# Layer-norm averages, expansions, key-value products and first loads rearranged in a fused transformer layer

### What does this kernel compute?

```python
def _feature_map(x, rf):
    proj = jnp.einsum('bhnd,fd->bhnf', x, rf) / jnp.sqrt(jnp.float32(NUM_FEATURES))
    norm = jnp.linalg.norm(x, axis=-1, keepdims=True)
    return jnp.exp(proj - norm)
...
q_prime = _feature_map(q, random_features)
k_prime = _feature_map(k, random_features)
kv = jnp.einsum('bhnf,bhnd->bhfd', k_prime, v)
normalizer = jnp.einsum('bhnf,bhf->bhn', q_prime, k_prime.sum(axis=2))
out = jnp.einsum('bhnf,bhfd->bhnd', q_prime, kv)
out = out / (normalizer[..., None] + 1e-06)
...
x = x + _L0_attn_ref(_layernorm(x, axis=-1), ...)   # out @ w_out.T + b_out
x = x + _L0_ffn_ref(_layernorm(x, axis=-1), ...)    # relu(x @ W1 + b1) @ W2 + b2
```

### What was edited?

- `averages`: the rounded sums and their rest now stand in one tile, in separate rows of each 32-row group (`rest` is -1 or 0 by row), so each average is one matmul and not two.
- The square of the mean is taken by ScalarE ahead of the copy of the mean; VectorE's `mean_square` is gone.
- `key_value` multiplies only the 64x64 block of each head, into one PSUM bank (B0) and not two.
- `expand_four` uses banks B0, B1, D0, D1 and comes right after the query features (j = 6, and j = 0 of the next s); `query_norms` and `denom` come one group later. One of two squares of the second layer norm moves ahead, the other behind four products.
- The first half of the values' weights is loaded in two loads; the first four value groups take 256 columns and two blocks of tokens each. In chunk 1 sums and averages come one value group later, and its scaling is in quarters.

```diff
@@ TensorE
-                warm(14)
+                warm(12)
...
-                for i, bank in enumerate((D0, D1)):
-                    t.matmul(bank, avg[i][:], part[0][:], start=True, stop=False)
-                    m = t.matmul(bank, avg[i][:], part[1][:], start=False, stop=True)
-                    m.then_inc(S["pe_avg" if i == 0 else "pe_avq"], 1)
+                t.matmul(D0, avg[0][:], part[:], start=True, stop=True).then_inc(S["pe_avg"], 1)
+                t.matmul(D1, avg[1][:], part[:], start=True, stop=True).then_inc(S["pe_avq"], 1)
...
-                        elif dc % 4 == 0:
+                        elif c == 1 and dc % 2 == 0:
+                            t.wait_ge(S["dve_u"], u_done(0) + 1 + dc // 2)
+                        elif c > 1 and dc % 4 == 0:
...
-                t.wait_ge(S["act_v"], 8 * c + 8)
+                t.wait_ge(S["act_v"], 8 * c + 7)
                 for p in range(8):
+                    if p == 4:
+                        t.wait_ge(S["act_v"], 8 * c + 8)
                     for s4 in range(4):
-                        i = mm(PB[:, p * 128:(p + 1) * 128],
-                               v_c[:, s4 * D + p * 128:s4 * D + (p + 1) * 128],
-                               kp_c[:, s4 * D + p * 128:s4 * D + (p + 1) * 128], s4, 4)
+                        for a in range(2):
+                            o = s4 * D + p * 128
+                            f = o + 64 * (a ^ p % 2)
+                            i = mm(B0[64 * a:64 * a + 64, p * 64:(p + 1) * 64],
+                                   v_c[:, o + 64 * a:o + 64 * a + 64], kp_c[:, f:f + 64], s4, 4)
...
-                        elif k == 5:
+                        elif k == 6:
                             ln1_sums(1)
-                        elif k == 6:
+                        elif k == 7:
                             ln1_averages(1)
-                        else:
                             key_value(0)
...
                     if 1 <= s <= 4 and j % 2 == 0:
                         query_features(s - 1, j)
+                    if 2 <= s <= 4 and j == 6:
+                        expand_four(s - 2, 0)
+                    if 3 <= s <= 5 and j == 0:
+                        expand_four(s - 3, 1)
...
-                    if j == 0:
+                    if j == 1:
                         if 2 <= s <= 5:
                             denom(s - 2)
                         if 1 <= s <= 4:
...
-                    if 2 <= s <= 4 and j in (4, 6):
-                        expand_four(s - 2, (j - 4) // 2)
@@ ScalarE
                     s.wait_ge(S["pe_avg"], c)
+                    s.wait_ge(S["act_rstd"], c)
+                    s.activation(out=msq[:], in_=D0, func=AF.Square).then_inc(S["act_msq"], 1)
                     s.copy(out=Mt[c % 2][:], in_=D0).then_inc(S["act_mean"], 1)
@@ VectorE
-                v.tensor_sub(part[1][:], D0, part[0][:]).then_inc(S["dve_lo"], 1)
+                v.scalar_tensor_tensor(out=part[:], in0=high[:], scalar=rest[:, 0:1], in1=D0,
+                                       op0=OP.mult, op1=OP.add).then_inc(S["dve_lo"], 1)
...
+            variance(0)
             v.wait_ge(S["act_mean"], 1)
-            first_center(0)
-            first_center(1)
-            variance(0)
-            for dc in range(2, 6):
+            for dc in range(4):
                 first_center(dc)
...
-                if ln == 0:
-                    ln2_square(0)
-                    ln2_square(1)
                 for j in range(8):
+                    if 2 <= sl <= 4 and j == 6:
+
+                        for g in (2, 3, 0, 1):
+                            normalise(sl - 2, g, FOUR[g])
+                    if 3 <= sl <= 5 and j == 0:
+                        for g in (2, 3, 0, 1):
+                            normalise(sl - 3, 4 + g, FOUR[g])
+                        if ln == 0:
+                            ln2_square(1)
...
                         residual(sl - 4, j)
+                        if sl == 4 and j == 6:
+                            ln2_square(0)
@@ GpSimd
-            load(by_blocks(wvb[:, 0:4096], 4), blocks(wv, 0, 4), "d_wva")
-            load(by_blocks(wvb[:, 4096:8192], 4), blocks(wv, 1, 4), "d_wvb")
+            load(by_blocks(wvb[:, 0:2048], 2), blocks(wv, 0, 2), "d_wva")
+            load(by_blocks(wvb[:, 2048:4096], 2), blocks(wv, 1, 2), "d_wvb")
+            load(by_blocks(wvb[:, 4096:8192], 4), blocks(wv, 1, 4), "d_wvc")
```

More of the change, by code:

```diff
@@ L29 @@
            "pe_avg", "pe_avq")
-ACT_SEMS = ("act_mean", "act_m0", "act_lnv", "act_rstd", "act_k", "act_v", "act_nk", "act_nk2", "act_kp",
+ACT_SEMS = ("act_mean", "act_lnv", "act_rstd", "act_k", "act_v", "act_nk", "act_nk2", "act_kp",
             "act_q", "act_qt", "act_e1", "act_e2", "act_e3", "act_sc", "act_kvb", "act_rr",
@@ L33 @@
             "act_msq", "act_l2s", "act_l2q", "act_rl")
-DVE_SEMS = ("dve_init", "dve_zero", "dve_xsq", "dve_msq", "dve_var", "dve_sub", "dve_u", "dve_ksq",
+DVE_SEMS = ("dve_init", "dve_zero", "dve_xsq", "dve_var", "dve_sub", "dve_u", "dve_ksq",
             "dve_kpre", "dve_kvs", "dve_ssb", "dve_qsq", "dve_den", "dve_qn", "dve_m",
             "dve_x2", "dve_l2q", "dve_l2v", "dve_l2s", "dve_u2", "dve_acc", "dve_o", "dve_lo")
-DMA_SEMS = ("d_bias", "d_x0a", "d_x0b", "d_x0c", "d_x0d", "d_wka", "d_wkb", "d_wkc", "d_wkd", "d_obk", "d_obq", "d_rf", "d_wva", "d_wvb", "d_x1a", "d_x1b", "d_x1c", "d_x1d", "d_x2",
+DMA_SEMS = ("d_bias", "d_x0a", "d_x0b", "d_x0c", "d_x0d", "d_wka", "d_wkb", "d_wkc", "d_wkd", "d_obk", "d_obq", "d_rf", "d_wva", "d_wvb", "d_wvc", "d_x1a", "d_x1b", "d_x1c", "d_x1d", "d_x2",
             "d_x3", "d_expf", "d_wq", "d_wo", "d_xr0", "d_xr1", "d_xr2", "d_xr3", "d_w1a", "d_w1b",
@@ L85, in build_nc @@
         onec = sbuf("onec_bf", [128, 8], BF16)
-        sel = [sbuf(f"sel{i}", [128, 32], BF16) for i in range(2)]
+        rest = sbuf("rest", [128, 1], F32)
         avg = [sbuf(f"avg{i}", [128, 128], BF16) for i in range(2)]
-        part = [sbuf(f"part{i}", [128, C1], BF16) for i in range(2)]
+        high = sbuf("high", [128, C1], BF16)
+        part = sbuf("part", [128, C1], BF16)
         expfb = sbuf("expf_bf", [128, 1024], BF16)
         obqb = sbuf("obq_bf", [128, 128], BF16)
-        kvs = sbuf("KV_sb", [128, 1024], F32)
+        kvs = sbuf("KV_sb", [128, 512], F32)
         kvb = sbuf("KV_bf", [128, 1024], BF16)
@@ L151, in build_nc @@
         EXP = [B0, B1]
-        FOUR = [B0, B1, K0, K1]
+        FOUR = [B0, B1, D0, D1]
         def out_bank(c, j):
@@ L170, in u_done @@
         def u_done(c):
-            return 8 + 2 * c
+            return (8, 12, 14, 16)[c]
         LAST = ((0, 512), (512, 768), (768, 1024))
@@ L181, in value_part @@
             return (k % 4, k // 4) if c == 0 else (k // 2, k % 2)
-        N_TABLE = 15
-        N_INIT = 24
+        N_TABLE = 14
+        N_INIT = 19
         def pe_prog(t):
@@ L210, in ln1_first @@
                 i.then_inc(S["pe_ssq"], 1)
-                warm(14)
+                warm(12)
             def sums(x, x2):
[L215 to L219, removed]
+                for k in range(4):
+                    for g in range(4):
+                        src = (x if g < 2 else x2)(4 * (g % 2) + k)
+                        m = mm(D0[32 * g:32 * g + 32, :], ones[:, 0:32], src, k, 4)
                 return m
             def averages(n):
-                t.wait_ge(S["act_hi"], n)
                 t.wait_ge(S["dve_lo"], n)
-                for i, bank in enumerate((D0, D1)):
-                    t.matmul(bank, avg[i][:], part[0][:], start=True, stop=False)
-                    m = t.matmul(bank, avg[i][:], part[1][:], start=False, stop=True)
-                    m.then_inc(S["pe_avg" if i == 0 else "pe_avq"], 1)
+                t.matmul(D0, avg[0][:], part[:], start=True, stop=True).then_inc(S["pe_avg"], 1)
+                t.matmul(D1, avg[1][:], part[:], start=True, stop=True).then_inc(S["pe_avq"], 1)
             def ln1_sums(c):
@@ L266, in value_group @@
                 n = 8 * c + k
-                s4, r = value_part(c, k)
                 if n == 0:
                     t.wait_ge(S["d_wva"], 16)
+                elif n == 2:
+                    t.wait_ge(S["d_wvb"], 16)
                 elif n == 4:
-                    t.wait_ge(S["d_wvb"], 16)
+                    t.wait_ge(S["d_wvc"], 16)
                 if k >= 2:
@@ L275, in value_group, with tokens @@
                     t.wait_ge(S["dve_kvs"], c)
-                for dc in range(8):
-                    i = mm(EXP[k % 2],
-                           U[:, c * 4096 + dc * C1 + s4 * 128:c * 4096 + dc * C1 + (s4 + 1) * 128],
-                           wvb[:, r * 4096 + dc * 512:r * 4096 + (dc + 1) * 512], dc, 8)
+                def tokens(s4, dc):
+                    return U[:, c * 4096 + dc * C1 + s4 * 128:c * 4096 + dc * C1 + (s4 + 1) * 128]
+                if c == 0 and k < 4:
+                    for h in range(2):
+                        for dc in range(8):
```

(82 more changed lines are left out.)

### What did one profiled run look like?

The page is one execution under the profiler, slowest core; times in us unless marked ns, Lnnn a source line. Parts: engine busy times, 40 slices in busy tenths (PEclk is TensorE's granted clock), DMA queues, the critical chain, the costliest instruction groups (busy, mean ns, idle before and its releaser), DMA issues.

```text
span 748.6 us, 10128 instructions; the slowest of 8 cores (746.1 to 748.6 us)
## 1 busy us (share of the span) xinstructions
PE 731.2 (98%) x3968; PEld 333.2 (45%) x3968; DVE 248.3 (33%) x331; ACT 231.3 (31%) x338; POOL 26.2 (4%) x42
## 2 busy tenths in 40 slices
PE   6999999999999999999999999999999999999997
PEld 2454555553333344444444444444444444444443
DVE  4365645236345797133013013013013013023023
ACT  2353534345766567330220220210210210310310
POOL 5000000000000000000000000000000000000000
PEclk9999999999999999999999999999999999999999
DMA  8998003392400444400071700160800260714015
GB/s 119 160 167 140 2 1 113 43 220 77 113 1 1 57 57 57 57 0 1 3 89 22 113 0 1 15 94 5 112 1 1 28 86 2 111 57 165 5 69 156
DMA packets 20638, 47.21 MB, mean 63 GB/s; under 512 B 1648, under 2 KB 2032, under 8 KB 20592
## 3 DMA queue, kind: packets, MB, share of 16 engines
q0 software_dynamic: 15456, 29.76, 28.2%
q1 hardware_dynamic: 5136, 16.80, 7.3%
HBM read 67.92 MB, written 8.39 MB: 102 GB/s over the span
## 4 chain that ended last, share of the span: by engine, by line
PE 89%; DMA 4%; DVE 3%; issue 2%; ACT 1%; POOL 1%; DVEq 0%; ACTq 0%; POOLq 0%
PE PA L189 31%; PE PB L189 23%; PE PC L189 17%; PE PD L189 15%; DMA wv_bf<-wv 4%; PE PC L304 1%; PE PD L218 1%; PE PC L373 1%; DVE qt_sb L946 0%; POOL wk_bf L1143 0%; DVE M_bf L932 0%; ACT q_c L663 0%; ACT qt_sb L667 0%; PE PD L227 0%; POOL xst L1143 0%
## 5 line engine op out<-in xcount | busy, mean ns | idle before, releaser
L834 ACT ACTIVATE wq_bf<-PB,b_sb 128x1024 bf16<-128x1024 f32 x32 | 35.7, 1114 | 265.8 <-PE PB L189 265.8
L189 PE MATMUL PC<-wq_bf,qt_sb 128*128 128x512 bf16 x512 | 115.7, 379 | 1.1 <-DVE x_sb L1130 1.1
L189 PE MATMUL PB<-u,qt_sb 128*128 128x512 bf16 x512 | 115.7, 379 | 0.0
L189 PE MATMUL PA<-u,qt_sb 128*128 128x512 bf16 x512 | 115.7, 379 | 0.0
L189 PE MATMUL PD<-wq_bf,qt_sb 128*128 128x512 bf16 (+1 forms) x512 | 114.9, 377 | 0.0
L1130 DVE TENSOR_TENSOR x_sb<-x_sb,PC 128x1024 f32<-128x1024 f32 x24 | 29.3, 1221 | 189.8 <-PE PC L189 189.8
L189 PEld LDWEIGHTS PC<-wq_bf,qt_sb 128*128 128x128 bf16 x512 | 50.1, 98 | 61.7 <-issue 1.6
L189 PEld LDWEIGHTS PB<-u,qt_sb 128*128 128x128 bf16 x512 | 50.0, 98 | 60.6 <-issue 0.4
L189 PEld LDWEIGHTS PA<-u,qt_sb 128*128 128x128 bf16 x512 | 50.0, 98 | 60.5
L189 PEld LDWEIGHTS PD<-wq_bf,qt_sb 128*128 128x128 bf16 x512 | 50.2, 98 | 59.7
L189 PE MATMUL PA<-u,wk_bf 128*128 128x512 bf16 x256 | 58.0, 379 | 1.8 <-DVE u L1016 1.4
(11 more groups left out here) (126 smaller groups left out, 510.4 us busy)
## 6 DMA issues: line engine op xcount, KB each, us to landing
qt_sb<-w POOLq DMA_DIRECT2D x16, 1024.0 KB, 11.1
x_sb<-xs SPq DMA_DIRECT2D x4, 2048.0 KB, 11.3
outT<-ostg SPq DMA_DIRECT2D x15, 512.0 KB, 3.4
xst<-xs POOLq DMA_DIRECT2D x8, 256.0 KB, 21.1
wk_bf<-wk POOLq DMA_DIRECT2D x4, 512.0 KB, 16.6
wv_bf<-wv POOLq DMA_DIRECT2D x2, 1024.0 KB, 28.9
xst<-xs POOLq DMA_DIRECT2D x2, 1024.0 KB, 24.0
wq_bf<-wq POOLq DMA_DIRECT2D x1, 2048.0 KB, 45.0
```

Of the source, the lines that this page charges most:

```text
L189: return t.matmul(out, lhsT, rhs, start=k == 0, stop=k == n - 1)
L834: s.activation(out=h_sb[:, (n % 8) * 1024:(n % 8 + 1) * 1024], in_=ps[:], func=AF.Relu, bias=b1s[:, g * 4 + n % 4:g * 4 + n % 4 + 1]).then ...
```

### How fast was the old version?

| what | value |
|---|---|
| median of 3 runs (lowest to highest) | 749.95 us (749.74 to 750.2) |
| the profiled execution's time | 750.19 us |
| its span, slowest core (all: 746.1 to 748.6) | 748.6 us |
| TensorE (PE) busy | 731.2 us, 98% |
| VectorE (DVE) busy | 248.3 us, 33% |
| ScalarE (ACT) busy | 231.3 us, 31% |
| mean DMA rate | 63 GB/s |
| granted TensorE clock, slowest core | 1.0 |

### What was predicted before the run?

The prediction took TensorE, busy in 98% of the span, as the bound: its stream and the waits in it. Its terms, -2.6 - 1.9 - 0.6 + 0.9 - 0.6 + 0.6 - 0.4 = -4.6 us, gave 745.3 us, between 742.8 and 747.6.

### Faster or slower?

Run time went up by 0.94%.

The changed kernel takes 757.11 us (median of 6 runs, 756.02 to 759.24) beside 750.12 us for the kernel before: a ratio of 1.0094, 95% interval 1.0077 to 1.0112. It is slower by 7 us, where 745.3 us was forecast. The profiled execution's spans go from 747.6 us (core 2) to 756.1 us (core 6), those of before from 746.1 to 748.6 us.

The account below looks back on a forecast made before the run.

Parts of the forecast that it names:

- The key-value products in halves: Key-value products: 128 matmuls take 7.8 us; twice as many 64x64 halves side by side should take slightly less, -0.6 us.
- The strongest way to slower: 256 small key-value matmuls not side by side, 61 ns each: +7.8 us, about 754 us; slower by over 0.2%: chance 0.03.
- The expansions: TensorE's waits around the expansions, 1.0 us for exponentials and 0.9 us for normalised products, go with new banks: -1.9 us.
- the fourth output part: At its start VectorE has more products and a square ahead of the second square, which TensorE's sums need: +0.9 us.
- the switch of tile shape: Expansions next to the query features: the switch may be paid once, an estimated -0.6 us.
- The averages: Layer norms: the 14 matmuls for the second part go; in six of seven norms, in a full stream, -2.6 us.
- Chunk 1: Seventh layer norm: averages one value group later, less TensorE work covers VectorE's centring and scaling, keys start later: +0.6 us.
- the first keys: First layer norm and values' first weights return 0.4 us at most, as VectorE's sixteen passes still set these keys.

### Why was the prediction wrong?

The main cause: TensorE ran out of instructions. The smaller key-value products pass so quickly that a block of 256 instructions that holds such a burst, with the key sums behind it, is used up before the next 16 KB have come. TensorE then stands still for 6.7 us in two gaps on the slowest core and works on at half clock for 3.4 and 2.8 us behind them, some 9.8 us in all as an estimate from these figures. With the 128-wide products put back and all else left as changed, the kernel took 749.9 us and not 757.1 us, though those products themselves are 3.0 us longer. With nothing added to the changed kernel but 64 fulfilled waits at the head of TensorE's program, which move the block ends, both gaps went and it took 751.0 us.

The Trainium skill, "Runtime: NRT & Kernel Launch", section "Instruction fetch mechanics", says that an engine's instructions come in blocks of 16 KiB, 256 of them, fetched on a queue of its own during the block before, and that the cost of a block's end is mostly hidden. The trace agrees with the blocks (34 packets of 16 KB, gaps 1280 records apart, five blocks). With the cost it agrees for most ends: of 34 on the slowest core, 32 show no gap of over 0.5 us without a releaser. The other two cost 1.45 and 5.24 us.

Point by point:

- *The key-value products in halves "should take slightly less: -0.6 us."* This step failed. The products gained more than that, 3.0 us, and the gain was the harm. The forecast let the time move only by what leaves TensorE's stream and by the waits in it, counted busy time by group, and put TensorE's supply of instructions at nothing; it did not ask how many instructions pass in how much time. A block with a burst in it held out 8.65 us on the slowest core (record 2491 at 157.1 us to the gap at 165.75 us), where the kernel before, with blocks counted from the same record, had used none between 27 and 312 us in less than 12.6 us. That is a risk and not a rule: another block of the changed kernel lasted 9.4 us without a gap, because the packet behind it started 0.4 us into it, and not 11.7 us.
- *The strongest way to slower: the small matmuls do not run side by side, 754 us.* The time came out on that side by another mechanism. 256 of them take 4.8 us, 19 ns each, so they do overlap.
- *Nothing in the sum stood for TensorE's clock.* The rows show 0.50, 1.2 GHz, from inside the gap of 5.24 us until 2.8 us behind it, with TensorE busy throughout those 2.8 us. Such a wait in a full stream cost more than its length.
- *The expansions: the two waits of 1.9 us go, and the fourth output part loses 0.9 us.* Right: no wait for the exponentials or, at the query features, for normalised products is left, and the new waits are 0.3 and 0.4 us. The further -0.6 us for paying the switch of tile shape once is a term that no run shows, one way or the other.
- *What was overlooked in the same move: the query norms one group later.* The folds, which multiply the output weights into the key-value products, are interleaved with the first of these groups. VectorE takes its work in order: it stood for 3.06 us at a query square that waits for the norms, the copy of the fold came behind that square, and TensorE waited 1.8 us for the copy. With the wide products put back, putting this one group back too took the kernel from 0.9994 to 0.9943 of the time before, 3.8 us. That is more than the wait, because behind it the clock was at 0.50 for 3.4 us on all eight cores, and eight matmuls took 3.43 us there, where the next eight took 1.90 us. In the changed kernel itself the wait is there too, but the clock fell behind it on one core of eight only, so there it cost little more than its length.
- *The averages: -2.6 us.* The 14 matmuls are gone as counted. With the wide key-value products and the early query norms put back, 746.65 us were measured (0.9943 of the time before), near the 745.9 us that the forecast sum gives without its key-value term. That bears out the sum of the other terms and no single one of them: some were off and partly cancelled, as the next point shows.
- *Chunk 1: +0.6 us.* The direction was right: the keys waited 1.9 us for u, the centred and scaled activations, and started 0.82 us later than before. The clock of 0.50 behind that wait was left out: it is there for 3.4 us on seven cores and 6.8 us on the eighth, where the kernel before shows none, and costs some 1.7 us by these figures. Against this the first keys started 1.07 us earlier than before (17.29 and 18.36 us on the slowest cores), where 0.4 us at most was forecast. Neither was run by itself.

What sets the gaps' size: with the 2 MB residual load held until after the last key sums, the larger gap fell from 5.24 to 1.13 us and the kernel took 752.6 us. The block of instructions travels on the same transfer engines, which that load kept 97% busy; the load put off the start of its packet, from 7.2 to 11.7 us into the block before, and did not stretch the packet, which took 0.9 us.

What stays open: why the block for the smaller gap, where the transfer engines were idle, was sent only at 94.9 us, 8.4 us after the block before it had begun, while three other packets of the first ten came within 1.1 us of that. What sets off a packet no run shows, nor why the same program meets a gap on one core and not on another. The small product alone in the kernel before showed its gap on three cores of eight and took 751.1 us, the time before to 0.1%; part of its gain went into a longer wait for u in chunk 1 (0.9 to 1.2 us, 0.3 to 0.5 us before).

### What carries over to other kernels?

Splitting matmuls into smaller ones multiplies instructions. Where a stretch of short ones is planned, count the instructions of any 256 in a row against the time that they last, and look in the trace for "issue" idle time inside a group without waits. Here two blocks used up in 8.7 and 9.7 us ended in a gap, and blocks of 9.4 and 6.8 us did not, so such a place is to be looked at and not counted as lost. Put no large load beside it. A burst can be cured by its place in the stream as well as by its size: the same work without the gaps took 6.1 us less. And a group that is moved moves, on every engine that waits for it, all that this engine has behind the wait in its order.

### What did the runs show of the hardware?

- Pairs of 128x64 matmuls beside each other, each with its own weight load, pass at 4.8 us / 256 = 19 ns each.
- A gap ended 2.2 to 2.7 us after the 16 KB packet of instructions had started (94.9 to 97.56 us, 168.8 to 170.99 us; the same on all six cores with both gaps).
- The granted clock also fell behind waits for other engines: to 0.50 for 3.4 us behind a wait of 1.83 us, where eight matmuls of 128x512 took 3.43 us and the next eight 1.90 us.
- With 64 fulfilled semaphore waits at the head of TensorE's program its first matmul started at 8.24 us and not at 3.65 us.
